# Keeping the transformed tiles of a two-layer spectral convolution in DRAM and bringing them back by transposing DMAs

## What was changed

At the end of each own tile's halves the Gram stage stores the whole high and low buffer, 128 patches by 64 slots by 384 float16, to a DRAM tensor `kept`, and ScalarE waits for that store before it writes the next tile's high parts. The buffer's layout becomes slot, part, channel. The third stage has no forward transform: transposing DMAs bring `kept` back, four loads a tile, with channels on the partitions, in three groups for each slot (high of channels 0 to 127; the last 64 high with the first 64 low; the last 128 low). `W` gets a fifth block, made by two copies between halves of the partitions, so that there are again five matmuls for each slot. The normalisation's shift goes in by one row of bias for each tile, the tile's scale by ScalarE's last step. All of the emptying of the mixing goes to ScalarE; `mixed` has three half-tile buffers, and the inverse has two sets of four PSUM banks. In the second stage some buffers lie elsewhere, and the bias comes from a single row. Cut to its core:

```diff
-XRING = 21
+XRING = 20
...
-XSCALE = 8.0
-XIN = 3
+LOADS = 4
+LOAD = SLOTS // LOADS
+GROUP = 2 * CH // P
+HALVES = 3
+WTILES = 5
+GRAM_END = GROUPS_K * 3 * CH
...
-        high_low = sb("high_low", [P, 2, SLOTS, CH], F16)
-        high, low = high_low[:, 0], high_low[:, 1]
+        high_low = sb("high_low", [P, SLOTS, 2, CH], F16)
+        high, low = high_low[:, :, 0, :], high_low[:, :, 1, :]
...
-        region = sb("region", [P, 2 * FREQS * CH])
+        region = sb("region", [P, FREQS * WTILES * CH // 2])
...
-        W = region[:].bitcast(F16).rearrange("p (k h r c) -> p k h r c", h=2, r=2, c=CH)
+        W = region[:].bitcast(F16).rearrange("p (k w c) -> p k w c", w=WTILES, c=CH)
...
+        kept = nc.dram_tensor("kept", (OWN, P, SLOTS * 2 * CH), F16)
...
+        hl = flat16.rearrange("p (s x n) -> p s x n", s=SLOTS, x=GROUP)
+        mixed = big[:, 0:HALVES * BLOCK * CH].rearrange("p (h s c) -> p h s c", h=HALVES, c=CH)
+        oring = [v.rearrange("p (q n) -> p q n", n=P)
+                 for v in (big[:, HALVES * BLOCK * CH:HALVES * BLOCK * CH + WIDE * P], wts[:].rearrange("p i r c -> p (i r c)"))]
...
                     sp.dma_start(xring[:, i % XRING], x_gram[i // CHUNKS, CHUNK_ORDER[i % CHUNKS]]).then_inc(x_in[i % XRING], 16)
+                    t, last = divmod(i - XRING + 1, CHUNKS)
+                    if last == 0 and 1 <= t <= OWN:
+
+                        sp.wait_ge(dc_low, t)
+                        sp.dma_start(kept.ap()[t - 1], flat16).then_inc(stored, 16)
...
                         if b == 0 and t:
 
                             act.wait_ge(gram_ready, t * ENTRIES)
+                            if t <= OWN:
+                                act.wait_ge(stored, 16 * t)
                         first = CHB * BANK_ORDER[b]
                         if t == 0 and b < UNSCALED:
                             act.wait_ge(fwd_scaled, 1)
...
+        def phases():
+
+            yield "mix", 0, 0
+            yield "mix", 0, 1
+            for t in range(OWN):
+                if t + 1 < OWN:
+                    yield "mix", t + 1, 0
+                yield "invert", t, 0
+                if t + 1 < OWN:
+                    yield "mix", t + 1, 1
+
+        def half_of(t, c):
+            return mixed[:, (2 * t + c) % HALVES]
 
         with nc.Block() as block:
             @block.sync
             def _(sp):
-                load_part(sp, 0)
-                load_part(sp, 1)
+                def load(t, c):
+
+                    cols = slice(2 * CH * LOAD * c, 2 * CH * LOAD * (c + 1))
+                    sp.dma_start_transpose(hl[:, LOAD * c:LOAD * (c + 1)].rearrange("p s x n -> p (s x) n"),
+                                           kept.ap()[t, :, cols]).then_inc(hl_in[c], 16)
+                for c in range(LOADS // 2):
+                    load(0, c)
                 for i, (lo, hi) in enumerate(G1_PARTS):
                     rows = slice(2 * lo, FROWS if hi == GROUPS_K else 2 * hi)
                     pairs = slice(lo, FROWS // 2 if hi == GROUPS_K else hi)
...
                         sp.dma_start(gtB[CB * h:CB * h + CB, pairs, :],
                                      filter_row(1, slice(rows.start + h, rows.stop, 2)).to_broadcast([CB, n, CH])).then_inc(g1_in[i], 16)
                 sp.wait_ge(both_ready, GROUPS_K)
...
+                for c in range(LOADS // 2, LOADS):
+                    load(0, c)
+
+                for kind, t, h in phases():
+                    if kind == "mix" and t + 1 < OWN:
+                        for c in range(LOADS // 2 * h, LOADS // 2 * (h + 1)):
+                            sp.wait_ge(mix_ready, UNITS * t + UNITS // LOADS * (c + 1))
+                            load(t + 1, c)
+                    if kind == "invert":
+                        for u in range(WIDES):
+                            m = t * WIDES + u
+                            sp.wait_ge(o_done, 2 * m + 2)
+                            for j in range(2):
+                                sp.dma_start(out[t, 2 * u + j],
+                                             oring[m % ORING][:, CPAIRS * j:CPAIRS * (j + 1), :]).then_inc(o_out[m % ORING], 16)
                 for s in range(ORING):
                     sp.wait_ge(o_out[s], 32 * len(range(s, OWN * WIDES, ORING)))
...
-                        ins = act.activation(W[:, 2 * g:2 * g + 2, 0, r, :], ps[:, banks, CH * r:CH * r + CH], ACT.Copy,
+                        ins = act.activation(W[:, 2 * g:2 * g + 2, 2 * r, :], ps[:, banks, CH * r:CH * r + CH], ACT.Copy,
                                              scale=WSCALE[:, r:r + 1])
                     ins.then_inc(w_high, 1)
 
...
+                def leave(t, c):
+                    half = half_of(t, c)
+                    for i in range(HALF_UNITS):
+                        n = UNITS * t + HALF_UNITS * c + i
+                        act.wait_ge(mix_ready, n + 1)
+                        act.copy(half[:, UNIT * i:UNIT * (i + 1), :].rearrange("p s c -> p (s c)"), psM[n % 4]).then_inc(mix_left, 1)
 
                 def finish(t, u):
                     m = t * WIDES + u
...
                         act.wait_ge(o_out[m % ORING], 32 * (m // ORING))
                     for h in range(2):
                         act.wait_ge(inv_ready, 4 * m + 2 * h + 2)
...
+                        first = 4 * (m % 2) + 2 * h
+                        src = ps[:, first:first + 2, :].rearrange("p r (n q) -> p q r n", q=WIDE)
+                        dst = oring[m % ORING][:, :, HALF * h:HALF * h + HALF].rearrange("p q (r n) -> p q r n", r=2)
+                        act.activation(dst, src, ACT.Copy, scale=FIN[:, t:t + 1]).then_inc(o_done, 1)
+
+                for kind, t, h in phases():
+                    if kind == "mix":
+                        leave(t, h)
                     else:
...
+                        for u in range(WIDES):
+                            finish(t, u)
 
             @block.tensor
...
+                def mix(t, c):
+                    for i in range(HALF_UNITS):
+                        v = HALF_UNITS * c + i
+                        n = UNITS * t + v
+                        if v % (UNITS // LOADS) == 0:
+                            pe.wait_ge(hl_in[v // (UNITS // LOADS)], 16 * (t + 1))
+                        if n >= 4:
+                            pe.wait_ge(mix_left, n - 3)
+                        if t and c and i == 0:
+
+                            pe.wait_ge(o_done, 2 * WIDES * t)
                         for j in range(UNIT):
                             s = UNIT * v + j
                             k = FREQ_OF[s]
...
+                            dst = psM[n % 4][:, CH * j:CH * j + CH]
+                            if s == 0:
+                                row = slice(BLOCK * t, BLOCK * t + 1)
+                                pe.matmul(dst, ones[row, :], bias_row[row, :], start=True, stop=False, tile_position=(BLOCK * t, 0))
+                            for w, x in enumerate((0, 0, 1, 1, 2)):
+                                mm = pe.matmul(dst, hl[:, s, x, :], W[:, k, w, :], start=(w == 0 and s > 0), stop=(w == WTILES - 1))
                         mm.then_inc(mix_ready, 1)
 
...
+                def invert(t):
+                    two = [half_of(t, c) for c in range(2)]
+                    for u in range(WIDES):
+                        m = t * WIDES + u
+                        if u % 2 == 0:
+                            pe.wait_ge(turned, BLOCKS * (2 * t + 1) + u + 2)
+                        if u == 1:
+
+                            pe.wait_ge(mix_left, min(UNITS * (t + 1) + HALF_UNITS, MIXES))
+                        for c in range(2):
+                            for a in range(2):
+                                for r in range(ROWS):
+                                    if m >= 2 and c == 0 and a == 0:
+                                        pe.wait_ge(o_done, 2 * (m - 2) + r // 2 + 1)
+                                    rows = slice(BLOCK * r, BLOCK * r + BLOCK)
+                                    cols = slice(CH // 2 * a + WIDE * u, CH // 2 * a + WIDE * (u + 1))
+                                    mm = pe.matmul(psO[m % 2][r][HALF * a:HALF * a + HALF, :], inv_sb[rows, c, :],
+                                                   two[c][rows, :, cols], start=(c == 0), stop=(c == 1),
+                                                   tile_position=(BLOCK * r, HALF * a))
+                                    if c == 1 and a == 1:
+                                        mm.then_inc(inv_ready, 1)
+
+                pe.wait_ge(w_turned, 2)
+                pe.wait_ge(rows_made, 1)
+                for kind, t, h in phases():
+                    if kind == "mix":
+                        mix(t, h)
                     else:
-                        mix(t)
+                        invert(t)
 
             @block.vector
...
+                ins.then_inc(rows_made, 1)
                 for g in range(GROUPS_K):
```

(142 more changed lines are left out.)

178 lines of the change are left out of this document (39 added, 139 removed).

## The computation

```python
# x: (4, 192, 256, 256) f32; w0, w1: (192, 192); filters: (192, 1, 1, 8, 5)
def conv(x, w, f):                      # per pixel mixing of channels, then a filter on 8x8 patches
    y = einsum('oc,bchw->bohw', w, x)
    yp = patches_8x8(y)
    return unpatch(irfft2(rfft2(yp) * f))

def gn(v):                              # 32 groups of 6 channels, over the whole image
    return (v - mean) / sqrt(var + 1e-5)

x = x + conv(gn(x), w0, f0)
x = x + conv(gn(x), w1, f1)
```

## Baseline

| what | value |
|---|---|
| device time, median of three (lowest to highest) | 817.57 us (817.5 to 821.08) |
| profiled execution, its own time | 816.98 us |
| its span on the slowest core | 815.1 us (cores: 805.4 to 815.1) |
| TensorE matmul busy | 680.9 us, 84% |
| VectorE busy | 604.7 us, 74% |
| ScalarE busy | 417.9 us, 51% |
| GpSimd busy | 122.1 us, 15% |
| read from and written to HBM | 88.95 MB, 25.20 MB |
| third stage, from its first piece | 473.5 us to the end |
| transposes of VectorE (48, 2223 ns each) | 105.2 us busy |
| last tile's six inverse units on the chain of waits | 771.6 to 809.6 us |

### Profiler output for the unedited kernel

One profiled execution on the slowest core, in us unless ns is written; L12 is line 12 of the kernel. 1 busy time (PEld: TensorE's weight loads), 2 busy tenths in 40 slices (PEclk: granted clock), 3 DMA queues, 4 the chain that ended last, 5 costly groups with the idle time before them and its releaser, 6 DMA issues.

```text
span 815.1 us, 17084 instructions; the slowest of 8 cores (805.4 to 815.1 us)
## 1 busy us (share of the span) xinstructions
PE 680.9 (84%) x7021; PEld 605.9 (74%) x7021; DVE 604.7 (74%) x1255; ACT 417.9 (51%) x750; POOL 122.1 (15%) x101
## 2 busy tenths in 40 slices
PE   2589999999999999845857897978897789788675
PEld 2579999999999999845746786955695568567621
DVE  0458888787878888979678578599569867995950
ACT  5866767676766716036012375246624562574133
POOL 0502332415050505630020000000000000000000
PEclk9699999999999999957988998999999899999955
DMA  8983928274554155022450045019803880382025
GB/s 264 343 270 112 281 57 254 84 230 110 203 153 159 54 195 98 2 78 59 103 131 0 1 159 190 1 55 283 280 5 94 255 272 2 127 274 105 1 111 199
DMA packets 32560, 115.24 MB, mean 141 GB/s; under 512 B 3476, under 2 KB 9060, under 8 KB 32100
## 3 DMA queue, kind: packets, MB, share of 16 engines
q1 hardware_dynamic: 31394, 112.50, 44.0%
q10 hardware_dynamic: 1090, 1.65, 0.7%
HBM read 88.95 MB, written 25.20 MB: 140 GB/s over the span
## 4 chain that ended last, share of the span: by engine, by line
PE 24%; DVE 22%; DMA 4%; issue 3%; ACT 3%; ACTq 0%; SPq 0%; DVEq 0%
PE ps L859 8%; DVE big L1089 8%; DVE high_low L1054 6%; PE ps L876 6%; PE ps L841 3%; PE ps L812 3%; DVE big L911 3%; DMA big<-x_patch 2%; ACT big L747 2%; PE ps L817 1%; DVE cent L1057 1%; DVE big L1098 1%; DMA little<-x_patch 1%; PE ps L783 1%; ACT high_low L727 1%
## 5 line engine op out<-in xcount | busy, mean ns | idle before, releaser
L387 PE MATMUL ps<-little,big 128*128 128x128 f32 x1504 | 175.8, 278 | 4.8 <-DVE high_low L513 3.6
L387 PEld LDWEIGHTS ps<-little,big 128*128 128x128 f32 x1504 | 172.3, 194 | 6.1 <-issue 5.6
L324 ACT ACTIVATE high_low<-ps 128x504 f16<-128x504 f32 x188 | 106.5, 593 | 86.3 <-PE ps L441 58.3
L859 PE MATMUL ps<-region,high_low 128*128 128x192 f16 x1280 | 112.7, 251 | 19.7 <-DVE high_low L1054 13.7
L859 PEld LDWEIGHTS ps<-region,high_low 128*128 128x128 f16 x1280 | 108.7, 100 | 25.6 <-DVE high_low L1054 16.6
L518 DVE SCALAR_TENSOR_TENSOR high_low<-high_low,ps 128x504 f16<-128x504 f16 x188 | 125.3, 669 | 0.0
L360 POOL TENSOR_SCALAR region<-high_low 128x504 f16<-128x504 f16 x64 | 92.1, 1468 | 137.4 <-ACT high_low L324 137.4
L433 PE MATMUL ps<-high_low 128*128 128x192 f16 x512 | 106.6, 246 | 3.3 <-DVE high_low L518 1.5
L435 PE MATMUL ps<-high_low 128*128 128x192 f16 x512 | 106.6, 247 | 0.0
L304 ACT ACTIVATE little<-big 128x1024 f16<-128x1024 f32 x96 | 100.8, 1051 | 9.8 <-DMA big<-x_gram 9.4
L1089 DVE STREAM_TRANSPOSE big<-big 128x1024 f32<-128x1024 f32 x48 | 105.2, 2223 | 0.2
(11 more groups left out here) (181 smaller groups left out, 917.7 us busy)
## 6 DMA issues: line engine op xcount, KB each, us to landing
big<-x_gram SPq DMA_DIRECT2D x96, 512.0 KB, 5.5
out<-big SPq DMA_DIRECT2D x48, 512.0 KB, 4.3
big<-x_patch SPq DMA_DIRECT2D x21, 768.0 KB, 8.1
little<-x_patch SPq DMA_DIRECT2D x11, 768.0 KB, 7.2
big<-by_frequency SPq DMA_DIRECT2D x1, 3840.0 KB, 16.2
big<-filter_rows SPq DMA_DIRECT2D x3, 768.0 KB, 5.8
big<-by_frequency SPq DMA_DIRECT2D x2, 960.0 KB, 11.7
big<-filter_rows SPq DMA_DIRECT2D x1, 1536.0 KB, 8.9
```

The source lines that it names most:

```text
L324: act.activation(high[:, 1:, first:first + CHB], psD[b % 4].rearrange("p (q a s) -> p s (q a)", a=2, s=SLOTS)[:, 1:, :], ACT.Copy, scale=f ...
L387: mm = pe.matmul(psD[b % 4][:, P * q:P * (q + 1)], xring[:, i % XRING, 4 * (b % 2) + q, :], fwd_sb[:] if n < UNSCALED else fwd_scale[:, t ...
L859: mm = pe.matmul(psM[i % 4][:, CH * j:CH * j + CH], xs[:, s, :], wt, start=(n == 0), stop=(n == len(todo) - 1))
```

## Measured

The edit saved 6.3% of the run time.

The changed kernel took 768.64 us (764.68 to 784.49) beside 818.29 us for the kernel before on the same chip: ratio 0.937, 95% interval 0.932 to 0.942. Ratios here compare undisturbed executions only, and where a kernel's executions were uneven the times of its undisturbed ones are given in place of its median.

The account below looks back on a forecast made before the run. The prediction took the DMA queue to bound the third stage, 53 us a tile. Gains of 88 us from the first mixing on and 23 us before it, less 30 us in the Gram stage: 818 - 111 + 30 = 737 us, range 695 to 790.

Parts of the forecast that it names:

- The lead of the first mixing: Before the third stage's first mixing: 31 us of forward pieces go, two half-partition copies cost 8 us, 23 us gained.
- The Gram stage's price: Gram stage: the next tile's halves wait for the 6.3 MB store, 7 to 8 us for each of four tiles, 30 us.
- The rate of the transposing loads: Third stage: transposing loads assumed at 200 GB/s, so 31 us to bring in a tile's 6.3 MB.
- the queue becomes the bound: Third stage: 31 us of loads plus 22 us of stores make 53 us per tile, above TensorE's 41 us.
- that inverse at 12.7 us: Third stage: the inverse of a tile, paced by ScalarE's 50.8/4 = 12.7 us, beside 28.2 us of mixing.
- The forecast of 223 us for this stretch: Third stage from first mixing: 26 us of mixing, three periods of 53, a 38 us tail; 223 in place of 311.
- The other side: Third stage: transposing loads at about 90 GB/s take 70 us a tile, period 92 us, time 850 us; slower 0.10.

## Afterwards

### Why the prediction was right on the whole, and where it was off

The main cause of the outcome, 818.3 to 768.6 us: the third stage lost its forward transform, and what was left could be ordered so that VectorE's transposes run under TensorE's mixing. From the first mixing to the end it went from 306.7 to 231.5 us (means over the cores). Step by step: leaving three of the four transforms, with their loads, out of the old order gave 47 us (259.6). The new order against the old one, both without loads or transforms of those tiles, gave another 43 us (216.2). The transposing loads take back some 12 to 18 us of that: the stage took 231.5 and 227.7 us with them, 213.1 with plain loads, 216.2 with none, and part of the spread is the granted clock. Taken in another sequence the steps might divide otherwise. The first tile's transform ahead of the first mixing gives 22.6 us more, and the stores in the Gram stage cost 45.8 us.

- **The lead of the first mixing.** 23 us of gain were forecast, 31 us of pieces less 8 for the copies of the fifth block; 22.6 were measured. The copies took 3.7 us, and the rest of the second stage some 5 us more than before, so the two misses cancelled.
- **The Gram stage's price.** 30 us were forecast, 7 to 8 for each own tile while the next tile's halves wait for the store; the stage got 45.8 us longer. The mechanism holds: with half of each store, landing in 12.0 us and not 23.4, the stage ended at 357.8 us, not 396.9. The wait was nearly rightly sized: ScalarE was idle for 62.6 us in the four waits of the slowest core, where it had been idle for 28.1 us in the same places, so 34 us. Left out of the sum was what follows a wait: the granted clock fell from 1.00 to 0.89 and 0.90, and the next transform took 24.5 us and not 23.0. Over the stage the clock was 0.94, and 1.00 with half of each store. Per own tile the period grew by 12.2, 9.6, 11.0 and 10.5 us on the slowest core, 43 us together. This is the larger of the two misses, 16 us beside 13 in the third stage.
- **The rate of the transposing loads.** 200 GB/s were assumed with no row behind it, and this came out nearly right: SyncE issued seven such loads of 1.57 MB in a row in 57.9 us, and the DMA engines moved 191 GB/s in that time, with a share of 1.05. Landing took 10.3 us for one such load, and 8.1 us for a plain one. The Trainium skill has it that on trn2 "transpose DMAs are as fast as regular DMAs" (Advanced Engine Details and Errata, X-Bar Transpose (TRN2)). Under Latency and other measured facts, in DMA: Bandwidth & Descriptors, the Trainium skill also has 261 GB/s for a transposing DMA with a middle dimension that isn't contiguous, measured on one kernel. This case's runs bear out neither, with 186 to 191 GB/s at full DMA engines where plain loads moved 230 GB/s at a share of 0.66, and the measurement decides.
- **What bounds a tile of the third stage.** The step that failed is "the queue becomes the bound", 31 us of loads and 22 of stores in a row, a period of 53 us. The period was 58.8 and 54.5 us on the slowest core, but not for that reason: with the loads of three tiles gone altogether the stage still took 216.2 us. A tile is two half-mixings, 32 us at a low clock or 27 at a full one, and then an inverse of 21 to 29 us under which no mixing runs. The forecast had put that inverse at 12.7 us, ScalarE's busy time alone. The second half-mixing shares PSUM with the inverse and waits until it is emptied; the emptying waits for two output buffers; and these wait for stores of 4 to 6 us each. Loads beside it hold the inverse back further, 28.7 us for the first tile's and 21.1 without loads, as the first store leaves SyncE's queue late. The forecast of 223 us for this stretch beside 231.5 owes its nearness to luck: its 53 us for a period came from a bound that wasn't one, and two errors leaned against each other. On the slowest core the first mixing took 31.8 us in place of 26, three periods 57.8 us each in place of 53, and what follows the last mixing 32 us in place of 38.
- **The other side.** The prediction's way to a slower kernel, transposing loads at 90 GB/s, did not occur.

SyncE's queue looked like the culprit in the trace, with 7.9 us for each transposing issue and the first output store behind them. A queue of its own did not help: issued by ScalarE, the stores went out at once, took up to 17.4 us to land in the first inverse, and the stage was no shorter (237.6 us beside 231.5 at the same clock). With plain loads, whose issue takes 0.32 us and which leave the DMA engines room, it was shorter; which of the two does it isn't shown.

What stays open: why the later tiles of the Gram stage, without stores, were still 1 to 3 us longer (41.1 and 39.4 us, before 38.4 and 38.2), though the granted clock of the slowest core was 1.00 there as before, and how the order's 43 us divide between the third half-buffer, the second PSUM set and ScalarE's emptying, which no run took apart.

### What to carry to other kernels

When a transform leaves a stage, ask what its going lets you reorder: here the new order, with the transposes under the matmuls, was worth 43 us beside the 47 of three transforms gone. A store out of a buffer that is reused at once has to land within the work that still reads the buffer: here 12 us did and 23 us did not, at about 10 us a tile, part of which is the clock that falls in the wait. When a store waits behind loads in one queue, look at the DMA share before you give it a queue of its own: here, at a share of 1.0 and more, the stores only waited elsewhere.

### What the runs showed of the hardware

- Transposing loads move small packets: the page counts 101844 packets under 512 bytes, with plain loads of the same bytes 3284; 98560 packets for 25.2 MB are 255 bytes each. They keep the DMA engines full at 186 GB/s, where plain loads need 0.57 of them for 195 GB/s.
- Issuing a transposing load holds SyncE for 7.9 us (6.1 to 9.9), a plain one of the same bytes for 0.32 us.
- A store of 3.1 MB lands in 12.0 us and one of 6.3 MB in 23.4 us, 262 and 269 GB/s, while loads are under way beside it.
- Four waits in which TensorE was nearly idle for some 8 us each went with a granted clock of 0.94 over the Gram stage (0.89 and 0.90 in one wait and the transform behind it), where it had been 1.00; with half of each store, and no such wait, it was 1.00.
- Output stores of 0.5 MB on ScalarE's queue landed in 3.7 us in the median and in 20.9 us at most; the one that the chain waited for 17.4 us ran beside transposing loads, at a DMA share of 1.17.
